# Half of a slot's projection products moved between the two transpose chunks of a wide attention unit

### What is the reference?

```python
mod = (_silu(c) @ wmod).reshape(4, 6, 1, -1)          # sa, ca, ga, sb, cb, gb
ga, gb = sign(ga)*max(|ga|, 0.25), sign(gb)*max(|gb|, 0.25)
h = layernorm(x) * (1 + ca) + sa
q, k, v = h @ Wq.T, h @ Wk.T, h @ Wv.T                # split into 16 heads
attn = softmax(where(causal, q @ k.T, -inf) / 8)
x = x + ga * ((attn @ v) @ Wo.T + bo)
h = layernorm(x) * (1 + cb) + sb
x = x + gb * (h @ W.T + b + top-2 of 8 LoRA experts, gated)
```

### What does the change do?

In a wide slot that has projection products, the transposes of the first chunk come first, then the first half of the products of that slot's first part, then the transposes of the second chunk; the other half of the products stays where it was, after the context products if there are any. This holds for the slots 4, 5, 8 and 9 of pairs 0 to 6 (8 to 12 products each, 24 in slot 5 of pair 6); the last pair has no projection products in these slots. The other engines' programs are the same.

```diff
-            def transposes(n, u):
+            def transposes(n, u, chunks=slice(0, 2)):
                 pe.wait_ge(norm_done, val(n, UNITS, u + 1))
-                for i, (k0, nk) in enumerate(unit_chunks(u), CHUNK0[u]):
+                for i, (k0, nk) in list(enumerate(unit_chunks(u), CHUNK0[u]))[chunks]:
                     seen = val(n, CHUNKS, i - 1)
                     if n == 0 and i < 2:
 
@@
                         scores(n, j)
                     if j == 1:
                         v_transposes(n, 0)
-                    if 2 <= j < UNITS + 2:
+                    if 2 <= j < UNITS + 2 and len(unit_chunks(j - 2)) == 2 and parts:
+                        transposes(n, j - 2, slice(0, 1))
+                        pair, unit, lo, hi = parts[0]
+                        middle = (lo + hi) // 2
+                        project(pair, unit, lo, middle)
+                        parts = [(pair, unit, middle, hi)] + parts[1:]
+                        transposes(n, j - 2, slice(1, 2))
+                    elif 2 <= j < UNITS + 2:
                         transposes(n, j - 2)
                     if j == 3:
                         v_transposes(n, 1)
```

### What does the profiler show before the change?

One profiled execution on the slowest core, in us unless ns is written; L12 is line 12 of the kernel. 1 busy time (PEld: TensorE's weight loads), 2 busy tenths in 40 slices (PEclk: granted clock), 3 DMA queues, 4 the chain that ended last, 5 costly groups with the idle time before them and its releaser, 6 DMA issues. The chain is left out here.

```text
span 527.5 us, 7301 instructions; the slowest of 8 cores (525.8 to 527.5 us)
## 1 busy us (share of the span) xinstructions
PE 481.1 (91%) x2613; PEld 409.2 (78%) x2613; DVE 399.0 (76%) x778; ACT 265.2 (50%) x490; POOL 107.6 (20%) x60
## 2 busy tenths in 40 slices
PE   0499999999999999999997999999998999999994
PEld 0477787888778878887885888888775877889994
DVE  4898769669848876975789498586988778994853
ACT  1397556647545645664673375454459327333110
POOL 1097303013011110301210111110009800001110
PEclk9999999999999999999999999999998999999998
DMA  8999435224430602433146337113926241001011
GB/s 231 337 335 289 125 79 160 80 81 95 145 81 26 181 33 82 120 120 100 55 128 165 116 83 236 41 40 109 273 98 220 67 115 41 1 1 41 40 42 40
DMA packets 16148, 61.33 MB, mean 116 GB/s; under 512 B 2160, under 2 KB 2544, under 8 KB 15088
## 3 DMA queue, kind: packets, MB, share of 16 engines
q1 hardware_dynamic: 16112, 60.87, 38.2%
HBM read 54.57 MB, written 2.10 MB: 107 GB/s over the span
## 5 line engine op out<-in xcount | busy, mean ns | idle before, releaser
L610 PE MATMUL psX<-hT_hi,W_hi 128*128 128x512 f32 x280 | 113.5, 406 | 0.0
L610 PE MATMUL psX<-hT_lo,W_hi 128*128 128x512 f32 x280 | 110.1, 393 | 0.0
L610 PE MATMUL psX<-hT_hi,W_lo 128*128 128x512 f32 x280 | 109.9, 393 | 0.0
L508 POOL TENSOR_TENSOR W_lo<-W_in,W_hi 128x1024 fp32r<-128x1024 f32 x21 | 50.9, 2427 | 252.0 <-ACT W_hi L893 252.0
L817 ACT ACTIVATE PT_hi<-psT 128x512 fp32r<-128x512 f32 (+1 forms) x96 | 47.2, 527 | 54.4 <-PE psT L578 54.1
L994 DVE TENSOR_SCALAR Pb<-Pb,rinv 128x256 f32<-128x256 f32 (+1 forms) x64 | 61.9, 966 | 0.3
L610 PEld LDWEIGHTS psX<-hT_hi,W_lo 128*128 128x128 f32 x280 | 52.6, 188 | 11.0
L610 PEld LDWEIGHTS psX<-hT_lo,W_hi 128*128 128x128 f32 x280 | 52.8, 189 | 8.9
L610 PEld LDWEIGHTS psX<-hT_hi,W_hi 128*128 128x128 f32 x280 | 52.8, 188 | 8.9
L1002 DVE TENSOR_TENSOR PT_lo<-psT,PT_hi 128x512 fp32r<-128x512 f32 (+1 forms) x96 | 54.3, 592 | 3.5 <-ACT PT_hi L817 3.3
L594 PE MATMUL psPV<-PT_hi,Vs 128*128 128x256 f32 x192 | 47.3, 284 | 5.6 <-DVE PT_lo L1002 3.9
(11 more groups left out here) (260 smaller groups left out, 978.8 us busy)
## 6 DMA issues: line engine op xcount, KB each, us to landing
late_w<-in_wlate SPq DMA_DIRECT2D x32, 512.0 KB, 5.5
W_in<-in_wqkv SPq DMA_DIRECT2D x23, 512.0 KB, 4.7
early_w<-in_wearly SPq DMA_DIRECT2D x16, 512.0 KB, 13.3
Ww_in<-in_w SPq DMA_DIRECT2D x4, 1160.0 KB, 9.9
xn<-in_x SPq DMA_DIRECT2D x8, 512.0 KB, 10.1
Qx<-Qs SPq DMA_DIRECT2D x16, 256.0 KB, 3.8
Wo_in<-in_wo SPq DMA_DIRECT2D x4, 1024.0 KB, 11.6
xt<-in_x SPq DMA_DIRECT2D x4, 512.0 KB, 6.6
```

The source lines that it names most:

```text
L508: pool.tensor_tensor(out=W[1][:, part, :, :], in0=W_in[:, n % 2, :, :], in1=W[0][:, part, :, :].bitcast(F32), op=ALU.subtract).then_inc(w_ ...
L610: last = pe.matmul(out, weight, moving, start=i == 0, stop=i == ZMM - 1)
```

### How long did it take before?

| | |
|---|---|
| time, median of 3 runs | 529.26 us (528.83 to 529.33) |
| the profiled execution's own time | 529.25 us |
| its span (slowest core, core 1) | 527.5 us; all cores 525.8 to 527.5 us |
| mean granted TensorE clock | 0.990 to 0.995 |
| TensorE matmul busy | 481.1 us, 91% |
| VectorE busy | 399.0 us, 76% |
| ScalarE busy | 265.2 us, 50% |
| GpSimd busy | 107.6 us, 20% |
| TensorE idle before the transposes, for PT_lo | 5.5 us, 8 times |
| TensorE idle before the context products, for PT_lo | 3.9 us, 4 times |

### What did the forecast say?

TensorE was taken as nearly always fed through the attention pairs, its few gaps being waits for PT_lo. 529.3 us plus 2.8 (four times 0.7), less a little for unseen slack, gave 531.9 us, range 529.6 to 533.4.

### Faster or slower?

New time over old: 1.0108, so slower.

The changed kernel is slower, by about 1%. In the first comparison it took 535.67 us against 529.3 us, ratio 1.0108 (95% interval 1.0077 to 1.0138). In a second one, beside the kernel before in the same rounds, it took 534.45 us against 529.5 us, ratio 1.0097 (1.0081 to 1.0112). The likeliest cost is therefore some 5 us, where 2.6 had been forecast.

The account below looks back on a forecast made before the run.

Parts of the forecast that it names:

- the right chain: Last wide unit: transposes, PT_hi, PT_lo, context product; second chunk starts four products later, so the context product comes 0.7 us later.
- pair 2: Taken, with pair 6, as nearly the same after the change; no loss was counted for it.
- the split in the slots 4 and 5: Slot 5's next products need Zs after four transposes instead of eight: about even, at most 0.1 us a pair.
- slack that did not show: A little taken off 529.3 + 2.8 us for slack that couldn't be seen, giving 531.9 us.
- The main cause: Last wide unit of a pair: four products moved ahead of the second chunk delay its last PT_lo and context product.
- The term for the chain: Pairs 0, 1, 3 and 5: context product 0.7 us later in each, 2.8 us in sum.
- Pairs 4 and 6: Pair 4 loses nothing, since VectorE comes to these PT_lo only at 283.53; pair 6 stays nearly the same.
- The wait for the copy Zs: Slot 5: products need Zs, copied from 261.99 to 262.59, after four transposes; at most 0.1 us a pair.
- The gain of slot 8: Second chunk's 0.18 us wait for a PT_lo is saved, but swallowed by TensorE's 0.29 us wait at the next unit.
- pair 4, which was taken to lose nothing: VectorE comes to these PT_lo only at 283.53, long after both chunks, so the pair loses nothing.

### Why was the prediction wrong?

The prediction forecast a slower kernel, by the right chain, and gave 531.9 us with 533.4 us as its upper end. The kernel measured 535.67 us, and 534.45 us when it was timed again. Two steps of it failed. The sum of what every core loses was 2.6 us and should have been 4.3: it put pair 2 and the split in the slots 4 and 5 at nothing, had the chain a little too small, and took 0.2 us off for slack that did not show. And it had no term for the step from what every core loses to the time of the slowest core, which is the metric.

In what follows, a wide unit is one whose transposes come in two chunks (in slots 4, 5, 8 and 9 of the eleven slots of a head pair); PT_hi is ScalarE's copy of a chunk, PT_lo VectorE's subtraction behind it, and a context product needs both. "Pairs" are the first seven head pairs, each measured from its first score product to that of the next, in the median of the eight cores.

**The main cause was named rightly and is shown.** In the last wide slot of a head pair, the second chunk's transposes start four products later (0.23 us each), and the context product that ends the chain transposes, PT_hi, PT_lo waits for them. With the split left in that slot alone, the seven pairs took 3.36 us more in sum, of the 4.27 us of the whole change. With all eight products between the chunks they took 8.9 us more, and 8.0 us on the four cores that kept the full clock. With the whole change, but the context products made to wait for the last PT_lo only at their fifth key tile, the pairs took 323.94 us against 324.12 us of the kernel before, and the kernel 529.24 us against 529.85 us. So most of the loss is the wait for the last PT_lo, and not the breaking up of the products.

The Trainium skill, "Perfetto Trace Analysis", section "Optimization Strategy", advises to find the gaps of the engine that matters and what blocks it, and to make those dependencies start sooner. The traces agree from the other side: here the dependency was made to start later, 0.92 us of products before the second chunk, and a gap of 0.49 us came, which was not there before.

**The term for the chain was a little too small: 0.7 us for each of four pairs.** From the slot's first transpose to the first context product it was 2.75 us and became 3.41 us, 0.66 us more, where 0.7 had been computed. But a context product that comes after an idle gap also costs more itself: its successor starts 0.22 us after it, not 0.11 us (149.05 to 149.27 in the changed kernel, against 144.35 to 144.46 before). With the split in that slot alone the pairs 0, 1, 3 and 5 grew by 0.76 us each, 3.0 us in sum where 2.8 was forecast.

```profile
149.05 0.39 PE L594 MATMUL psPV<-PT_hi,Vs 128*128 128x256 f32 x1 [0.49 <-DVE PT_lo L1009]
...
149.27 0.28 PE L595 MATMUL psPV<-PT_lo,Vs 128*128 128x256 f32 x1
```

**Pair 2 was taken as nearly the same, and wasn't.** There TensorE waited for this PT_lo before the change too, 0.23 us (in this pair VectorE works on the gate rows as well); the split left in the last wide slot alone made it 0.48 us, and the pair grew by 0.27 us. Pairs 4 and 6 were indeed the same there (0.01 and 0.02 us).

```profile
191.31 0.38 PE L594 MATMUL psPV<-PT_hi,Vs 128*128 128x256 f32 x1 [0.23 <-DVE PT_lo L1002]
```

**The wide slots 4 and 5 were taken as even, and this step failed.** The split left in slots 4, 5 and 8 costs 0.89 us of pair time, 0.11 to 0.21 us in each of the pairs 1 to 6 and nothing in pair 0. In pair 1, from score product to score product, slot 4 grew from 4.55 to 4.60 us and slot 5 from 4.07 to 4.17 us, and slot 8 gave nothing back. Slot 5 of pair 1 in the changed kernel, its first four transposes and the products behind them, and the eight transposes and the first product of the same slot before:

```profile
129.07 0.60 PE L578 MATMUL psT<-identf,Pb 128*128 128x128 f32 x4
129.46 0.50 PE L610 MATMUL psX<-hT_hi,W_hi 128*128 128x512 f32 x1
129.79 0.40 PE L610 MATMUL psX<-hT_lo,W_hi 128*128 128x512 f32 x1
130.03 0.40 PE L610 MATMUL psX<-hT_hi,W_lo 128*128 128x512 f32 x1
130.26 0.40 PE L610 MATMUL psX<-hT_hi,W_hi 128*128 128x512 f32 x1
```

```profile
125.12 1.04 PE L578 MATMUL psT<-identf,Pb 128*128 128x128 f32 x8
125.92 0.47 PE L610 MATMUL psX<-hT_hi,W_hi 128*128 128x512 f32 x1
```

The first product after transposes is followed by the next after 0.33 us, the others after 0.24 us. These 0.09 us are paid at every return to the products, and a split adds one return. The two blocks of four transposes give back only half of it: up to the first product they take 0.39 and 0.36 us, where the block of eight took 0.80 us. That is 0.04 us of the 0.10; most of the rest is that the next products after a return start up to 0.01 us further apart than those in a long stretch (0.227 us). The wait for the copy Zs, which had been the worry, shows as idle time only twice, 0.22 us in pair 0 and 0.25 us in pair 6.

**The gain of slot 8 was swallowed, as forecast.** The 0.18 us wait for a PT_lo between the chunks vanished in the changed kernel, and TensorE's wait for VectorE at the next wide unit grew from 0.29 to 0.41 us.

**What the sum left out: the slowest core.** The time is that of the slowest of eight cores, and 4.27 us of pair time is what every core lost. In the second comparison the mean of the eight cores' spans grew by 4.6 us (526.4 to 531.0 us), and the slowest core was 1.4 us above that mean where it had been 1.2 us. In the first comparison the slowest core of the changed kernel was 2.1 us above the mean (533.3 against 531.3 us). Two things are seen there.

One lies ahead of the change. In the first profile of the changed kernel the slowest core was at its first scores at 65.0 us where the median core was at 61.4, before any changed instruction. It waited 2.81 us for the first hT_hi, and behind that eight products of its first projection ran with the clock halved. When the changed kernel was profiled again, no core was late (61.6 us at most) and that execution took 533.09 us, 3.84 us above the profiled 529.25 us of before. First scores as late as 63.1 us stand in the profiles of other kernels of this study too.

The other is in pair 4, which was taken to lose nothing since VectorE comes late there. That holds at the full clock: with the split in the last wide slot alone it grew by 0.01 us. But TensorE waits there for more than 2 us, in the kernel before too, and on some cores the clock is halved behind that wait. Before, the slow products came behind both chunks and cost 0.2 us at most. In the changed kernel half of them stand ahead of the second chunk: in its second profile three of the eight cores took 50.0 to 50.2 us for that pair, the others 49.6. How much each of the two adds to the slowest core over many runs remains open.

### What carries over to other kernels?

When a block that feeds a chain over other engines is put off by filler work, count the cover that is left behind its last piece, not the total cover: behind the last chunk's transposes four products hid 1.0 us, and PT_hi and PT_lo needed 1.66 us (from the chunk's first transpose to the context product 2.01, less 0.35 for the transposes). If a consumer's first products need only the early pieces, let it wait piece by piece: that brought the pairs back to 323.94 us, where they had been at 324.12, though some 1.1 us of this came from waits that the kernel before has as well. And when the sum forecasts what every core loses, leave room above it for the slowest core.

### What did the runs show of the hardware?

In pair 4 TensorE waits for a PT_lo for 2.1 to 2.2 us on every core, in all kernels of this study. On some of the cores a stretch at the lower clock, 1.2 GHz of 2.4, followed, and on the others none: four of eight before, two of eight in the first profile of the change and four in the second. In the kernel with all eight products between the chunks it was four. Busy time by stretch of its slowest core (PEclk is the granted clock), on which TensorE had waited 2.09 us:

```profile
core 7: us, PE busy (x) PEld busy (x) DVE busy (x) ACT busy (x) POOL busy (x), PEclk, DMA share, GB/s
284.50:286.30 1.80, 0.00 (x0) 0.01 (x1) 1.76 (x5) 0.00 (x0) 0.00 (x0) 1.00 0.38 34
287.00:290.00 3.00, 3.00 (x8) 2.20 (x7) 2.94 (x4) 0.58 (x1) 0.00 (x0) 0.50 0.85 244
293.00:296.00 3.00, 3.00 (x20) 2.70 (x19) 2.48 (x4) 1.60 (x3) 0.00 (x0) 1.00 0.24 40
```

The eight products then took 0.43 us each and not 0.23, 1.6 us in sum, and on such cores the pair took about 51 us instead of 49.4. In the kernel before the same place shows six to eight such slow products on four cores, and it cost 0.2 us at most, since TensorE had to wait for VectorE behind them anyhow: pair 4 is 49.4 to 49.6 us on all cores. What the lower clock costs thus depends on what stands behind the slow products: little where a wait of 1.4 us swallows them, all of it where the second chunk, and with it the chain, comes behind them.

The late core of the first profile of the changed kernel shows the same ahead of the pairs, behind its wait of 2.81 us for hT_hi, which ended at 55.48 us. Two cores of the kernel before waited 2.33 us at this place and kept the full clock. The stretches of the late core, in the same columns:

```profile
50.00:54.00 4.00, 2.66 (x15) 1.87 (x13) 3.76 (x5) 0.75 (x2) 2.10 (x2) 1.00 0.46 113
56.50:58.50 2.00, 2.00 (x7) 1.57 (x6) 0.93 (x2) 1.09 (x2) 0.00 (x0) 0.56 0.16 64
58.50:60.50 2.00, 2.00 (x7) 1.58 (x6) 1.91 (x4) 1.90 (x5) 0.00 (x0) 0.58 0.00 0
```

The Trainium skill, "TensorE: Matmul & The Clock Gate", section "What's actually happening", names 1.2 and 2.4 GHz as the only two levels; the 0.50 of the first of these tables agrees with it.
